# Attention times values for eight heads in one block, with 16 places for transposed probabilities over the startup buffers

## What was changed

`attend` takes eight heads in one call, a whole tile, in place of four; it is called twice for each sequence, five slots after the last of its eight heads. `pv_done` counts 32 blocks in place of 64. `pT` has 16 places in place of 8 and lies in one tensor `shared` together with `pk`, `sc` and `moved`, which had tensors of their own.

```diff
-KEPT = 8
+KEPT = 16
...
-        pT = sb("pT", [P, KEPT, 2 * 3, P], F16)
...
-        pk = sb("pk", [P, IN_FLIGHT, 3 * S], I32)
-        sc = sb("sc", [P, IN_FLIGHT, 3 * S])
+        shared = sb("shared", [P, 8 * 3 * S])
+        pk = shared[:, 0:9 * S].bitcast(I32).rearrange("p (c n) -> p c n", n=3 * S)
+        sc = shared[:, 9 * S:18 * S].rearrange("p (c n) -> p c n", n=3 * S)
+        moved = shared[:, 18 * S:24 * S].bitcast(I32).rearrange("p (a n) -> p a n", n=3 * S)
+        pT = shared[:, :].bitcast(F16).rearrange("p (h c q) -> p h c q", h=KEPT, q=P)
...
-        moved = sb("moved", [P, 2, 3 * S], I32)
...
-                    sp.wait_ge(pv_done, (h - KEPT) // 4 + 1)
+                    sp.wait_ge(pv_done, (h - KEPT) // 8 + 1)
...
-                    act.wait_ge(pv_done, 4 * (b - 1))
+                    act.wait_ge(pv_done, 2 * (b - 1))
...
-                dve.wait_ge(pv_done, 4 * (b + 1))
+                dve.wait_ge(pv_done, 2 * (b + 1))
...
-                b, part = divmod(u, 4)
-                tile, odd = divmod(part, 2)
+                b, tile = divmod(u, 2)
                 for r in range(PAIRS):
-                    pe.wait_ge(pT_loaded[r], pairs_moved(r, 4 * u + 4))
-                if part == 0:
+                    pe.wait_ge(pT_loaded[r], pairs_moved(r, 8 * u + 8))
+                if tile == 0:
...
-                for kt, (c0, c1, first_token) in enumerate(((0, 2, 0), (2, 3, P))):
-                    for vp, pp in ((0, 0), (0, 1), (1, 0)):
-                        for quadrant in range(4):
-                            h = 4 * u + quadrant
+                for odd in range(2):
+                    for kt, (c0, c1, first_token) in enumerate(((0, 2, 0), (2, 3, P))):
+                        for vp, pp in ((0, 0), (0, 1), (1, 0)):
+                            for quadrant in range(4):
+                                h = 8 * u + 4 * odd + quadrant
...
-                    for part in range(4):
-                        if n == START[STEPS * done + 4 * part + 3] + (4 if tail and part == 3 else 5):
-                            attend(4 * done + part)
+                    for part in range(2):
+                        if n == START[STEPS * done + 8 * part + 7] + (4 if tail and part == 1 else 5):
+                            attend(2 * done + part)
```

More of the change, by code:

```diff
@@ L1002, in attend @@
                         pe.wait_ge(o_normed, b)
-                for kt, (c0, c1, first_token) in enumerate(((0, 2, 0), (2, 3, P))):
-                    for vp, pp in ((0, 0), (0, 1), (1, 0)):
-                        for quadrant in range(4):
-                            h = 4 * u + quadrant
[L1007 to L1012, removed]
+                for odd in range(2):
[3 more added lines that the diff above has]
+                                h = 8 * u + 4 * odd + quadrant
+                                r = 32 * quadrant
+                                op = nc.tensor.matmul(o_ps[r:r + 32, S * tile + first_token:S * tile + S],
+                                                      v_pad[:, vp, b % 2, kt, head_of(h % STEPS), :],
+                                                      pT[:, h % KEPT, 3 * pp + c0:3 * pp + c1, :].rearrange("p c q -> p (c q)"),
+                                                      start=odd == 0 and kt == 0 and vp == 0 and pp == 0,
+                                                      stop=odd == 1 and kt == 1 and vp == 1, skip_group_check=True)
                 op.then_inc(pv_done, 1)
```

## What the kernel has to compute

```python
xn = _layernorm(x, axis=-1)
# attention: keys and values come through a latent of 64
q = (xn @ Wq).reshape(B, S, H, hd)
k = ((xn @ Wkv) @ Wk).reshape(B, S, H, hd)
v = ((xn @ Wkv) @ Wv).reshape(B, S, H, hd)
mask = (ki <= qi) & ((qi - ki < 128) | (ki < 16))
scores = where(mask, einsum('bqhd,bkhd->bhqk', q, k) * hd ** -0.5, min)
attn = softmax(scores)
o = einsum('bhqk,bkhd->bqhd', attn, v).reshape(B, S, D) @ Wo
# feed-forward: weights of 2048 x 256 unpacked from 4-bit codes and scales
inter = gelu(xn @ Wg.T) * (xn @ Wu.T)
out = x + o + inter @ Wd.T
```

## Baseline

| | before |
|---|---|
| median of 3 runs | 731.25 us |
| the profiled execution's own time | 731.46 us |
| its span | 729.7 us |
| TensorE matmuls busy | 696.7 us (95%) |
| VectorE busy | 612.0 us (84%) |
| ScalarE busy | 592.3 us (81%) |
| GpSimd busy | 472.6 us (65%) |
| granted TensorE clock | 0.999 |
| chain that ended last | TensorE 65%, VectorE 18%, issue 8%, ScalarE 4% |

### Its profile

One profiled execution on the slowest core, in us unless ns is written; L12 is line 12 of the kernel. 1 busy time (PEld: TensorE's weight loads), 2 busy tenths in 40 slices (PEclk: granted clock), 3 DMA queues, 4 the chain that ended last, 5 costly groups with the idle time before them and its releaser, 6 DMA issues.

```text
span 729.7 us, 21738 instructions
## 1 busy us (share of the span) xinstructions
PE 696.7 (95%) x7404; PEld 589.1 (81%) x7404; DVE 612.0 (84%) x2252; ACT 592.3 (81%) x1938; POOL 472.6 (65%) x606
## 2 busy tenths in 40 slices
PE   4888999999999999999999999999999999999997
PEld 2677888878788888888888878888888887878886
DVE  7888479788979888888888897888888979888875
ACT  4544588888989898988898889888898988888962
POOL 5356457675766667676767676766676766666753
PEclk9999999999999999999999999999999999999999
DMA  5420429675866776797659676978577957787460
GB/s 176 133 86 16 146 49 227 132 172 113 203 132 157 158 174 132 139 180 180 146 117 218 116 171 143 178 157 175 117 178 121 207 113 166 133 174 145 88 117 15
DMA packets 247177, 103.97 MB, mean 142 GB/s; under 512 B 203780, under 2 KB 241156, under 8 KB 247068
## 3 DMA queue, kind: packets, MB, share of 16 engines
q1 hardware_dynamic: 247068, 102.60, 66.1%
HBM read 31.27 MB, written 20.97 MB: 72 GB/s over the span
## 4 chain that ended last, share of the span: by engine, by line
PE 65%; DVE 18%; issue 8%; ACT 4%; POOL 3%; DMA 1%; DVEq 0%; SPq 0%; POOLq 0%; ACTq 0%
PE gu L868 30%; PE acc L868 15%; PE so L868 5%; PE m L868 5%; PE so L1008 4%; PE r_ps L868 3%; DVE chain L760 3%; DVE probs L747 3%; DVE inter L773 2%; DVE i_hi L780 2%; DVE chain L754 2%; POOL p_pieces L378 2%; ACT probs L508 1%; DVE moved L608 1%; ACT w_hi L444 1%
## 5 line engine op out<-in xcount | busy, mean ns | idle before, releaser
L371 POOL TENSOR_TENSOR i_lo<-inter,i_hi 128x256 f16<-128x256 f32 x256 | 183.8, 718 | 237.9 <-DVE i_hi L780 194.8
L868 PE MATMUL gu<-xT_hi,w_hi 128*128 128x256 f16 x1024 | 280.5, 274 | 12.1 <-DVE inter L773 8.2
L508 ACT ACTIVATE probs<-probs,nmax 128x128 f32<-128x128 f32 (+1 forms) x512 | 230.0, 450 | 63.2 <-DVE nmax L747 60.1
L868 PE MATMUL gu<-xT_lo,w_hi 128*128 128x256 f16 x1024 | 280.0, 273 | 0.0
L868 PE MATMUL gu<-xT_hi,w_lo 128*128 128x256 f16 x1024 | 280.0, 273 | 0.0
L747 DVE CUSTOM_DVE_ANT_0 probs<-so,mask 128x128 f32<-128x128 f32 (+1 forms) x512 | 176.9, 351 | 74.4 <-PE so L868 64.5
L378 POOL TENSOR_TENSOR p_pieces<-probs,p_pieces 128x384 f16<-128x384 f32 x256 | 233.8, 915 | 5.4 <-ACT p_pieces L444 2.1
L444 ACT ACTIVATE p_pieces<-probs 128x384 f16<-128x384 f32 x256 | 131.4, 513 | 3.9 <-ACT probs L508 0.4
L868 PE MATMUL acc<-w_hi,i_hi 128*128 128x256 f16 x480 | 130.9, 273 | 1.3 <-POOL i_lo L371 0.9
L868 PE MATMUL acc<-w_lo,i_hi 128*128 128x256 f16 x480 | 130.8, 273 | 0.0
L868 PE MATMUL acc<-w_hi,i_lo 128*128 128x256 f16 x480 | 130.8, 273 | 0.0
(11 more groups left out here) (93 smaller groups left out, 949.9 us busy)
## 6 DMA issues: line engine op xcount, KB each, us to landing
q_rows<-q_pieces SPq DMA_DIRECT2D x16, 512.0 KB, 3.5
k_rows<-k_pieces SPq DMA_DIRECT2D x32, 256.0 KB, 3.4
q_stack<-q_rows SPq DMA_DIRECT2D x16, 512.0 KB, 4.4
k_stack<-k_rows SPq DMA_DIRECT2D x32, 256.0 KB, 4.1
x_in<-x SPq DMA_DIRECT2D x16, 256.0 KB, 3.4
x_res<-x SPq DMA_DIRECT2D x16, 256.0 KB, 4.3
out<-o_sb SPq DMA_DIRECT2D x15, 256.0 KB, 3.0
pk<-packed SPq DMA_DIRECT2D x8, 384.0 KB, 4.6
```

The costliest lines, as they stand in the source:

```text
L371: nc.gpsimd.tensor_tensor(i_lo[:, n % 4, :], inter[:, n % 3, :], i_hi[:, n % 4, :], ALU.subtract).then_inc(i_split, 1)
L508: op = nc.scalar.activation(probs[:, h % PROBS, c0:c1], probs[:, h % PROBS, c0:c1], ACT.Exp, bias=nmax[:, h % 4, t:t + 1], scale=-1.0, acc ...
L868: op = nc.tensor.matmul(out_, w, moving, start=begin and j == 0, stop=end and j == len(terms) - 1, skip_group_check=loose)
```

## Timing with the edit

Change in run time: +0.57%.

| | before | after |
|---|---|---|
| median (4 runs each) | 731.31 us | 735.25 us |
| lowest to highest | 729.74 to 731.39 | 735.09 to 735.39 |
| the profiled execution's own time | 731.46 us | 735.39 us |
| its span | 729.7 us | 733.6 us |
| TensorE matmuls busy | 696.7 us | 694.0 us |

The ratio after to before is 1.0057, with a 95% interval of 1.0042 to 1.0072. The prediction was 726.0 us.

A forecast was written before the change was run, and what follows sets the result against it. The prediction took TensorE to bound the kernel: 6.7 us removed by halving the blocks, less 1.5 us for VectorE's later input, gave a saving of 5.2 us and 726.0 us, between 722.0 and 730.0 us.

The forecast's parts named there:

- The time named: Slower case: TensorE waits 0.3 us more per long block, 10 us over the 6.7 us gain, about 734.5 us; chance 0.09.
- the mechanism: A block of 48 holds scores and gate products back about 1.2 us, starving VectorE, so TensorE then waits for it.

## Review

### Why the prediction was wrong

The main cause: one of the two blocks that the change moves in each sequence had cost almost no time where it was. (A slot is one step of the feed-forward part with the attention laid beside it; slot 0 is that of a sequence's first head.) The block for heads 0 to 3 stood in slots 7 and 8, a stretch that VectorE paces. In sequence 9 (counted from 0) the stretch took 5.74 us with the block and 5.74 us without it, with VectorE busy for all 5.74 in both. On the average of 13 sequences VectorE was busy for 5.76 of 5.92 us there, taking the block of 0.70 us out shortened these slots by 0.13 us, and putting it into slot 11, where TensorE's stream waits for only 0.07 us, cost 0.49 us. That is 0.36 us lost a sequence, 5.8 us if all 16 are like these, against 0.22 us gained (3.5 us in all) at the other joined block, that of heads 8 to 15. The difference, 2.2 us by the unrounded means, is the larger part of the 3.9 us measured; 0.04 and 0.05 us more in slots 2 and 9 add 1.4 us.

Point by point:

- *TensorE bounds the kernel, since it is busy for 196.5 of 200 us, so whatever leaves its stream shortens the run nearly one for one.* This step failed. The share is a mean over slots with different limits, and matmuls overlap in the records (records of 0.27 us start 0.11 us apart). The stretch itself told it in the trace of before: in slots 7 and 8 of sequence 9 VectorE was busy for 5.74 of 5.74 us. Joining only heads 8 to 15 made the kernel 2.9 us faster (728.59 against 731.44 us, ratio 0.9963), joining only heads 0 to 7 made it 6.6 us slower (738.01 us, 1.0087); the two add up to 3.7 us slower.
- *A block has about 0.21 us of overhead, and halving the blocks removes 32 x 0.21 = 6.7 us.* The overhead was right: a block of 48 takes 1.19 us of the stream in place of 2 x 0.70, and the idle time at block starts fell from 13.1 to 6.5 us. The Trainium skill says in TensorEngine Tiling (Array Packing), section Key Properties, that a change of tiling mode drains TensorE; the trace agrees in that products start 0.20 us apart on entering such a block and 0.15 us on leaving it, where 0.11 is usual. The sum was wrong, since for 16 of the 32 joins the time was not given back.
- *16 places over the startup buffers cost nothing.* Right: with them and blocks of four the kernel took 731.31 us against 731.44.
- *About 1.5 us is lost because the long block keeps VectorE's input back; with 0.3 us more of waiting a block it would be 734.5 us.* The time named is near the measured one by chance (its sum takes 32 x 0.3 as 10 us; with 9.6 it is 734.2), for the mechanism isn't what happened. The gaps in TensorE's stream grew from 0.64 to 1.21 us a sequence in slots 7 and 8, which have no block now; in slots 4, 5 and 6 and in slot 11, where the long blocks are, they stayed as they were, within 0.01 us.
- What paces slots 7 and 8 is VectorE with a load above its mean: from 458.43 us on, in sequence 9 of the kernel after, it has, beside its work of every slot, the normalisation of the attention (0.68 us), the lo piece of the keys (0.68 us), the statistics for the moments of a later sequence (0.74 us), and a cast that takes 0.77 us in place of 0.28. With the statistics and GpSimd's lo piece of the attention's output cut down in these slots, the blocks of eight were 1.6 us faster than the blocks of four (723.49 and 725.11 us), the stretch of sequence 9 took 4.99 us without the block and 5.71 us with it, and over 13 sequences taking the block out gave back 0.47 us in place of 0.13. This shows that the pace of these slots is what hid the block. Even so, putting it into slot 11 cost 0.52 us, so by the lengths of these slots joining heads 0 to 7 came out about even, and the lead is that of the other join. With half of VectorE's polynomial left out everywhere the eights remained 1.2 us slower by the medians (725.41 and 724.24 us, in ranges that overlap): in sequence 9 VectorE was still busy for all of the stretch, 5.47 us, and over 13 sequences taking the block out gave back 0.19 us.

The Trainium skill says in Perfetto Trace Analysis, section Optimization Strategy, that a kernel can have regimes in which another engine is the most contended, and that interleaving them may help. The trace agrees: the schedule of before had TensorE's block of 0.70 us in VectorE's 5.74 us, and the change undid that.

What stays open: the slots account for 3.7 of the 3.9 us; no run shows why slots 2 and 9 grew by 0.04 and 0.05 us; and why TensorE's stream kept gaps of 0.39 to 0.49 us in slot 8 of sequences 2 to 6, and of 1.02 us in all in sequence 8, after the statistics and the lo piece were cut down was not tried.

### What to carry to other kernels

Before work is moved or joined, price it in the stretch that it leaves and in the one that it enters, each by the engine that is busy throughout: work in a stretch that another engine paces can be almost free, and moving it out then turns its time into a wait (here 0.13 of 0.70 us came back). A cost per block times the number of blocks holds only where every block stands on the path. Here the half of the change that leaves a TensorE-paced slot was worth having alone (728.59 us against 731.44), and the other half was not (738.01 us).

### What the runs showed of the hardware that was not expected

A cast of VectorE can be held by a GpSimd instruction that is under way. In the kernel after, VectorE's timeline has

```profile
459.63 0.28 DVE L782 CAST i_hi<-inter 128x256 f16<-128x256 f32 x1
...
462.04 0.77 DVE L782 CAST i_hi<-inter 128x256 f16<-128x256 f32 x1
```

and GpSimd's has

```profile
461.50 1.16 POOL L394 TENSOR_TENSOR o_lo<-o_norm,o_hi 128x512 f16<-128x512 f32 x1
```

The second cast ends at 462.81, 0.15 us after GpSimd's instruction ends at 462.66. In the trace of before, 74 of the 224 casts start while a GpSimd instruction runs; they take 0.57 us in the mean, the other 150 take 0.29 us, and 65 of the 74 end 0.14 to 0.15 us after GpSimd's instruction does. The 14 that start under `o_lo` take 0.76 to 1.25 us; two of the 74, under other instructions, end before GpSimd's does. With `o_lo` cut to 64 of 512 columns, and VectorE's statistics cut too, GpSimd's instruction took 0.31 us and the cast of 0.77 us took 0.38. The Trainium skill says in SBUF — State Buffer, section Who interferes with whom, that VectorE and GpSimd share one pair of ports, that casts can take it, and that whichever comes second waits until the first has finished. The trace agrees with these numbers. So in a trace a VectorE record can be long because of what GpSimd does, and cutting VectorE's own work need not shorten it: with half of its polynomial left out, the same cast took 0.90 us.
